# Null values placed by two diagonal copies, and their products moved into the wait for normalised tokens, in a three-layer block on eight cores

## The chip, the cores and the metric

One Trainium2 chip, all eight cores. The same program runs on every core, each on its own half of the tokens of one sequence (four sequences, two cores each), and no core waits for another. The metric is the device time in microseconds of the slowest core.

## What is computed

`x` is 4 sequences of 1024 tokens, 128 wide. Three layers are added to it one after the other: half of a feed-forward layer with experts, attention, and half of the same feed-forward layer again, each on a layer-normalised `x`. Cut to what matters here, attention is

```python
xn = (x - mu) * rsqrt(var + LN_EPS) * gamma          # 128 wide
q, k, v = xn @ w_q, *split(xn @ w_kv)                # 16 heads of 64
nkv = null_kv.reshape(HEADS, NUM_NULL_KV, 2, 64)     # 2 null keys and 2 null values for each head
k = concatenate([nkv[:, :, 0], k]); v = concatenate([nkv[:, :, 1], v])
q = l2norm(q) * q_scale; k = l2norm(k) * k_scale
sim = q @ k.T * 8.0 + alibi; sim = where(causal, sim, -max)
out = softmax(sim) @ v
return out.reshape(b, n, 1024) @ w_out
```

The null keys and null values depend on the inputs alone, not on the tokens. Since a null value enters the result as probability times value times `w_out`, the kernel multiplies the null values of all heads by `w_out` once, ahead of the first scores.

## The kernel before

A core holds 1024 tokens in 8 tiles of 128: 4 of its own (the queries) and 4 that serve as keys only. The first feed-forward layer runs over all 8 tiles, attention and the second feed-forward layer give results for the own 4. Attention goes over 8 pairs of heads. The engines run side by side and meet at semaphores. The order of the steps on each engine is written out in four long tables (`PE_ORDER`, `ACT_ORDER`, `DVE_ORDER`, `POOL_ORDER`); a step is named by kind and pair, so `QO2.1` is the projection of own tile 2 for pair 1, `QX` a projection of key tiles, `C0.0` the transposes of the normalised queries of pair 0, `S` scores, `PV` probabilities times values, and `NV.0` the step with the null products.

Ahead of the tables stands an opening that is the same for every pair (TensorE from line 946, ScalarE from 1036, VectorE from 1220, POOL 748 and 749). In order of time:

- POOL clears `null_keys` (L748) and `nvb`, the buffer of placed null values (L749). `nvb` has 1024 columns: 8 pairs, 4 repeats (one for each own tile), 32 columns (8 pairs by 2 heads by 2 null values). It lies in the second half of `prob[3]`, the probabilities of own tile 3, which are not needed yet; the first half holds `zn`, the normalised tokens.
- TensorE turns the null keys and values into `outT` (L946, L947). ScalarE copies the keys into place (L1040), TensorE multiplies them by `wqT` (L950, 16 instructions, two for each fp32 product), then makes six products of the identity to keep its clock up (`keep_clock`, L82, 12 instructions).
- VectorE computes mean, variance and an inverse root of the variance in eight small steps (L74, L1221, L1222, L42 to L51), then its four tiles of `zn` (L1227). ScalarE centres the other four (L1044) as soon as the negated mean is there, and scales them (L1060) when the root is.
- Between centring and scaling ScalarE places the null values of pairs 0 to 3 into `nvb`, two copies of 64x8 for each pair (L1052), and those of pairs 4 to 7 later, after the high halves of the tokens.
- TensorE turns `zn` (L956), keeps its clock with six more products (L82), while ScalarE makes the high half `xh` (L1067) and VectorE the low half `xl` (L1234).
- Then the tables begin: projections of pair 0 and of pair 1 (L904 to L906), and `NV.0`, which is `null_part`: a wait for `nvb_ready`, eight products of `nvb` with `wo` into the last quarter of `outT` (L936, 16 instructions), and twelve products of tokens with null keys (L941 to L943). After it `QO2.2`, `QX1.2` and `C0.0` (L915), which waits for `unit`, the normalised vectors of pair 0 (VectorE and POOL, L738).
- ScalarE copies the projections of pair 0 (L1011, L1025), VectorE squares them (L1154), sums the squares (L1143), takes the inverse root and normalises (L738). When `NV.0` is done ScalarE copies `null_raw` (L1088) and writes `nvo` (L1090), which the first `PV` and the last output step need.

The granted clock of TensorE has two levels in these records, 1.00 (2.4 GHz) and 0.50 (1.2 GHz).

Of the kernel before, what the change touches and what calls it, by code (L numbers as in the profile page):

```python
# [20 lines left out]
P = 128  # L21
# [57 lines left out]
def keep_clock(nc, ident, out, products):  # L79

    for _ in range(products):
        nc.tensor.matmul(out, ident[:, :], ident[:, :], start=True, stop=True)  # L82
# [476 lines left out]
def attention(nc, x, ident, small, wh, wl, dist, shared, bn, bn_next):  # L559

    gcol, nk, wo, wqT = small
    slope_neg, key_scale, null_bias, blk, nkn = shared
    ROWS, _, DH = nk.shape
    HP = wo.shape[1]
    NULL = 2
    NK = x.shape[1]
    SLOTS = NK // 2
# [3 lines left out]
    with ExitStack() as ctx:  # L571
# [35 lines left out]
        prob = [sb(f"prob{t}", [P, 2, wide(t)]) for t in range(SLOTS)]  # L607
        probT = [sb(f"probT{t}", [P, 2, wide(t)]) for t in range(SLOTS)]
# [16 lines left out]
        scaled = tile_vectors[0][:, 0:SLOTS, :]  # L625

        zn = prob[SLOTS - 1][:, 0, :].rearrange("p (t d) -> p t d", t=NK)
        nvb = prob[SLOTS - 1][:, 1, :].rearrange("p (m s c) -> p m s c", m=HP, s=4)

        ring = [ctx.enter_context(nc.psum_tensor(f"a_ring{k}", [P, 4 * P], F32)) for k in range(RING)]  # L630
        outT = ctx.enter_context(nc.psum_tensor("a_outT", [P, 4 * P], F32))
# [18 lines left out]
        nvb_zeroed = sem("nvb_zeroed")  # L650
        nvb_ready = sem("nvb_ready")
# [79 lines left out]
        spare = next(k for k in range(RING) if k not in turning and k != idle)  # L731
# [15 lines left out]
        def _(pool):  # L747
            nc.gpsimd.memset(null_keys[:, :, :], 0.0).then_inc(null_keys_zeroed, 1)  # L748
            nc.gpsimd.memset(nvb, 0.0).then_inc(nvb_zeroed, 1)  # L749
            for s, pair in pool_order:  # L750
# [30 lines left out]
                if s[0] == "NA":  # L781
                    _, t, h, c = last_shift(pair)

                    wait_freed(pool, ("S", t, c), pair, h)
                    nc.gpsimd.tensor_tensor(null_arg[:, :, :, :], neg_max[r][:, :, :].unsqueeze(3).to_broadcast([P, SLOTS, 2, NULL]), null_neg[r][:, :, :, :], ALU.subtract).then_inc(null_arg_ready, 1)
# [10 lines left out]
        def _(pe):  # L796
# [35 lines left out]
            def run(s, pair):  # L832
                r = pair % 2
                if s[0] == "S":
                    _, t, c = s

                    for g in range(1 + chunks(t)):
                        emptied(("C", g), pair)
                    first, end = 4 * P * c, min(4 * P * (c + 1), wide(t))
                    both = [fill_bank(s, pair, h) for h in range(2)]  # L840
                    tile = slice(P * t, P * t + P)
                    for h in range(2):
                        nc.tensor.matmul(both[h][1][:, 0:end - first], qh[r][own[h], tile], kh[r][own[h], first:end], start=True, stop=False)  # L843
                    for h in range(2):
                        nc.tensor.matmul(both[h][1][:, 0:end - first], qh[r][own[h], tile], kl[r][own[h], first:end], start=False, stop=False)  # L845
                    for h in range(2):
                        nc.tensor.matmul(both[h][1][:, 0:end - first], ql[r][own[h], tile], kh[r][own[h], first:end], start=False, stop=True).then_inc(full[both[h][0]], 1)  # L847
# [60 lines left out]
                if s[0] == "NV":  # L908
                    null_part()
# [21 lines left out]

            def null_part():

                pe.wait_ge(nvb_ready, 1)
                for m in range(HP):
                    ins = nc.tensor.matmul(outT[:, 3 * P:4 * P], nvb[:, m, :, :], wo[:, m, :], start=(m == 0), stop=(m == HP - 1))  # L936
                width = 2 * NULL * HP
                for t in range(SLOTS):
                    c = slice(2 * P * t, 2 * P * t + P)
                    out = outT[:, width * t:width * (t + 1)]  # L940
                    nc.tensor.matmul(out, xh[:, c], null_wh[:, :], start=True, stop=False)  # L941
                    nc.tensor.matmul(out, xh[:, c], null_wl[:, :], start=False, stop=False)
                    ins = nc.tensor.matmul(out, xl[:, c], null_wh[:, :], start=False, stop=True)  # L943
                ins.then_inc(null_products, 1)
# [4 lines left out]
            for m in range(HP):  # L949
                ins = nc.tensor.matmul(ring[idle][:, 4 * m:4 * m + 4], wqT[:, m, :], null_keys[:, m, :], start=True, stop=True)  # L950
            ins.then_inc(null_w_full, 1)
            keep_clock(nc, ident, ring[spare][:, 0:P], 6)
            for q in range(NK // 4):
                pe.wait_ge(zn_ready[q], 1)
                for t in range(4):
                    ins = nc.tensor.transpose(ring[turning[q]][:, P * t:P * t + P], zn[:, 4 * q + t, :], ident[:, :])  # L956
# [18 lines left out]
        def _(act):  # L975
            def run(s, pair):
                r = pair % 2
                if s[0] == "Tc":
                    _, t, h, g = s
                    wait_full(act, ("T", t, h, g), pair)  # L980
                    k, bank = bank_of(("T", t, h, g))
                    c, e = 4 * P * g, min(4 * P * (g + 1), wide(t))
                    nc.scalar.copy(probT[t][:, h, c:e], bank[:, 0:e - c]).then_inc(freed[k], 1)  # L983
# [55 lines left out]
            for h in range(2):  # L1039
                ins = nc.scalar.copy(null_keys[own[h], :, NULL * h:NULL * h + NULL], keys[own[h], :, h, :])  # L1040
            ins.then_inc(null_keys_ready, 1)
            act.wait_ge(nm_ready, 1)
            for t in range(NK // 2, NK):
                ins = nc.scalar.activation(zn[:, t, :], x[:, t, :], ACT.Identity, bias=nm[:, t - NK // 2:t - NK // 2 + 1])  # L1044
            ins.then_inc(zn_centred, 1)
            act.wait_ge(nvb_zeroed, 1)
            values = outT[:, 2 * P:2 * P + ROWS].rearrange("p (h c) -> p h c", c=4)[:, :, 1:4:2]

            def place_values(m):

                for h in range(2):
                    ins = nc.scalar.copy(nvb[DH * h:DH * h + DH, m, :, 4 * m + 2 * h:4 * m + 2 * h + 2], values[DH * h:DH * h + DH, 2 * m + h, :].unsqueeze(1).to_broadcast([DH, 4, 2]))  # L1052
                return ins

            for m in range(HP // 2):
                place_values(m)
            act.wait_ge(zn_centred, 1)
            act.wait_ge(rstd_ready, 1)
            for t in range(NK // 2, NK):
                ins = nc.scalar.activation(zn[:, t, :], zn[:, t, :], ACT.Copy, scale=rstd[:, t:t + 1])  # L1060
# [3 lines left out]
            for q in range(2):  # L1064
                act.wait_ge(zT_full, q + 1)

                nc.scalar.activation(in_key_order(xh, q), by_slot(ring[turning[q]]), ACT.Copy, scale=gcol[:, 0:1]).then_inc(high_made, 1)  # L1067
            for m in range(HP // 2, HP):
                ins = place_values(m)
            ins.then_inc(nvb_ready, 1)  # L1070

            def scale_last_head(act):

# [10 lines left out]
            for s, pair in act_order:  # L1084
                run(s, pair)
                if s[0] == "NV":
                    act.wait_ge(null_products, 1)
                    nc.scalar.copy(null_raw[:, :, :, :, :], outT[:, 0:P].rearrange("p (t m h c) -> p t m h c", t=SLOTS, m=HP, h=2)).then_inc(null_raw_ready, 1)  # L1088
                    for t in range(4):
                        ins = nc.scalar.activation(nvo[:, t, :], outT[:, 3 * P:4 * P], ACT.Copy, scale=blk[:, t:t + 1])  # L1090
# [150 lines left out]
def build(nc, d, out):  # L1241
# [8 lines left out]
    with ExitStack() as ctx:  # L1250
# [167 lines left out]
        with nc.sbuf_tensor("w_all", [P, HP + 1, 3, P], F32) as w_all, nc.sbuf_tensor("hb1", [P, NE, ES // NE, N // GROUP], F32) as hb1:  # L1418
            ffn(nc, x, TILES, ident, tie, weights, (choice_loaded, experts_loaded), "f1_", hb1, hb_zeroed, opening, bn_next=bn_a)
        attention(nc, x, ident, (gcol, nk, wo, wqT), wh, wl, dist, (slope_neg, key_scale, null_bias, blk, nkn), bn_a, bn_2)  # L1420

        def store(sp, x_added):
# [74 lines left out]
```

## Time and profile before

| what | value |
|---|---|
| three timed runs | 257.15, 258.86, 258.15 us; median 258.15 |
| profiled execution | 256.81 us |
| its slowest core, 7, from first to last instruction | 255.0 us |
| the fastest core, 6 | 250.3 us |
| busy on core 7: TensorE, VectorE, ScalarE, POOL | 236.6, 189.4, 160.1, 98.1 us |
| first feed-forward layer, attention, second feed-forward layer on core 7 (first instruction of attention 48.4, last `PV` copy 220.5) | 48, 172, 35 us |

A profile is one execution. Its times count from the first instruction of the core that is looked at, so the same step stands at another time on another core. In a row of the timeline the first number is the start and the second the length of a run of like instructions, and the brackets give the idle time ahead of it and what ended that. A matmul's length includes its drain, so two in a row overlap.

### The profile page before, as it was taken

The numbers are of one execution on the slowest core, as the hardware profiler recorded it, in microseconds if no ns is written. First come the engines' busy times: TensorE is split into PE (matmuls) and PEld (weight loads), VectorE is DVE, ScalarE is ACT, GpSimd is POOL, SyncE is SP. The second block draws the span as 40 slices with busy tenths as digits, with TensorE's granted clock in tenths as the row PEclk, the third lists the DMA queues.
The fourth block names the chain that finished last, engine by engine and source line by source line (L and its number), as shares of the span: only waits on it lengthen the run. The fifth ranks groups of instructions, "written<-read, shape, count | busy, mean of one in ns | idle before, by whom it ended". The sixth has DMA issues, their size and how long they took to land. (4 is left out here: it accounts for less than half of the span.)

```text
span 255.0 us, 7503 instructions; the slowest of 8 cores (250.3 to 255.0 us)
## 1 busy us (share of the span) xinstructions
PE 236.6 (93%) x2845; PEld 210.6 (83%) x2845; DVE 189.4 (74%) x523; ACT 160.1 (63%) x423; POOL 98.1 (38%) x261
## 2 busy tenths in 40 slices
PE   6988969899798999999999999999999999977995
PEld 6956868789786988989988988988979889765893
DVE  4466545857869789988969799788989798365443
ACT  2424853286567959948949948948948768314321
POOL 8701756100839466564147237549046001000000
PEclk9999979979989999999999999999999999999999
DMA  6998440000000000000000000000000000000001
GB/s 148 295 326 293 101 155 0 4 0 3 0 0 1 3 1 3 1 3 1 3 3 0 3 3 3 4 0 3 0 3 3 1 3 0 3 0 4 4 3 44
DMA packets 3220, 9.06 MB, mean 36 GB/s; under 512 B 496, under 2 KB 2416, under 8 KB 2800
## 3 DMA queue, kind: packets, MB, share of 16 engines
q1 hardware_dynamic: 3184, 8.58, 11.1%
q8 instruction: 23, 0.38, 0.6%
q14 instruction: 13, 0.11, 0.1%
HBM read 8.31 MB, written 0.26 MB: 34 GB/s over the span
## 5 line engine op out<-in xcount | busy, mean ns | idle before, releaser
L990 ACT ACTIVATE a_prob<-a_prob,a_neg_max 128x1024 f32<-128x1024 f32 (+3 forms) x64 | 53.3, 837 | 23.4 <-DVE a_neg_max L1118 23.4
L1118 DVE CUSTOM_DVE_ANT_0 a_prob<-a_ring,dist,a_null_min 128x512 f32<-128x512 f32 (+1 forms) x64 | 44.7, 740 | 8.1 <-PE a_ring L847 7.6
L855 PE MATMUL a_ring<-ident,a_prob 128*128 128x128 f32 x320 | 42.8, 275 | 0.0
L873 PE MATMUL a_outT<-a_probT,a_v 128*64 128x128 f32 x640 | 38.9, 275 | 0.0
L873 PEld LDWEIGHTS a_outT<-a_probT,a_v 128*64 128x64 f32 x640 | 34.6, 137 | 4.2 <-issue 3.2
L855 PEld LDWEIGHTS a_ring<-ident,a_prob 128*128 128x128 f32 x320 | 35.5, 140 | 2.9 <-issue 1.7
L762 POOL TENSOR_TENSOR a_square<-a_vectors 128x512 f32<-128x512 f32 x21 | 21.6, 1040 | 24.7 <-ACT a_vectors L1011 17.1
L983 ACT COPY a_probT<-a_ring 128x512 f32<-128x512 f32 (+1 forms) x56 | 27.7, 554 | 4.1 <-PE a_ring L855 3.9
L82 PE MATMUL f_ps<-ident 128*128 128x128 f32 x150 | 22.8, 306 | 4.1 <-POOL ident L1333 2.2
L82 PEld LDWEIGHTS f_ps<-ident 128*128 128x128 f32 x150 | 20.7, 216 | 5.7 <-POOL ident L1333 2.2
L904 PE MATMUL a_ring<-wh,a_xh 128*128 128x256 f32 (+2 forms) x72 | 24.5, 341 | 0.0
L1104 DVE COPY a_probT<-a_ring 128x512 f32<-128x512 f32 (+1 forms) x40 | 22.1, 575 | 2.9 <-PE a_ring L855 2.6
L738 POOL TENSOR_TENSOR a_unit<-a_vectors,a_rnorm 128x512 f32<-128x512 f32 x22 | 22.5, 1043 | 1.7 <-POOLq L68 1.1
L906 PE MATMUL a_ring<-wh,a_xl 128*128 128x256 f32 (+2 forms) x72 | 22.0, 306 | 0.0
L905 PE MATMUL a_ring<-wl,a_xh 128*128 128x256 f32 (+2 forms) x72 | 22.0, 306 | 0.0
L1118 DVE CUSTOM_DVE_ANT_0 a_prob<-a_ring,dist,a_half_min 128x512 f32<-128x512 f32 (+1 forms) x32 | 20.8, 672 | 1.3 <-PE a_ring L847 0.9
L843 PE MATMUL a_ring<-a_kh,a_qh 64*128 64x512 f32 (+1 forms) x96 | 19.9, 409 | 0.7 <-DVE a_neg_max L1118 0.5
L261 PE MATMUL f_ps<-hb,w 128*128 128x128 f32 x128 | 17.4, 295 | 3.0 <-issue 2.5
L261 PEld LDWEIGHTS f_ps<-hb,w 128*128 128x128 f32 x128 | 16.1, 206 | 3.6 <-issue 2.5
L847 PE MATMUL a_ring<-a_kh,a_ql 64*128 64x512 f32 (+1 forms) x96 | 17.3, 352 | 0.0
L845 PE MATMUL a_ring<-a_kl,a_qh 64*128 64x512 f32 (+1 forms) x96 | 17.3, 352 | 0.0
L339 DVE TENSOR_TENSOR f_R<-f_ps,b 128x256 f32<-128x256 f32 (+1 forms) x15 | 8.2, 550 | 11.5 <-PE f_ps L261 11.4
(183 smaller groups left out, 467.3 us busy)
## 6 DMA issues: line engine op xcount, KB each, us to landing
w<-in_W SPq DMA_DIRECT2D x2, 2048.0 KB, 12.4
w_all<-in_w_qkv SPq DMA_DIRECT2D x1, 1728.0 KB, 20.8
x<-in_x SPq DMA_DIRECT2D x2, 256.0 KB, 3.3
wo<-in_w_out SPq DMA_DIRECT2D x1, 512.0 KB, 5.2
wqT<-in_w_qT SPq DMA_DIRECT2D x1, 512.0 KB, 6.7
dist<-in_dist SPq DMA_DIRECT2D x1, 512.0 KB, 8.0
out_x<-x SPq DMA_DIRECT2D x2, 128.0 KB, 1.9
small<-in_small SPq DMA_DIRECT2D x1, 69.5 KB, 3.6
```

What stands on the lines that cost most here:

```text
L82: nc.tensor.matmul(out, ident[:, :], ident[:, :], start=True, stop=True)
L261: ins = nc.tensor.matmul(r_bank(j)[:, P * k:P * k + P], w2[:, e, :], h, start=True, stop=True)
L738: ops.tensor_tensor(unit[:, g, :, :, :], vectors[pair % 2][:, g, :, :, :], rnorm[:, g, :, :].unsqueeze(3).to_broadcast([P, 4, 2, DH]), ALU ...
L855: ins = nc.tensor.transpose(bank[:, P * (j % 4):P * (j % 4) + P], prob[t][:, h, P * j:P * j + P], ident[:, :])
L873: ins = nc.tensor.matmul(outT[own[h], P * t:P * t + P], v[pair % 3][:, j, own[h]], probT[t][:, h, P * j:P * j + P], start=(j == 0), stop=( ...
L904: nc.tensor.matmul(out, xh[:, c], high, start=True, stop=False)
L905: nc.tensor.matmul(out, xh[:, c], low, start=False, stop=False)
L906: ins = nc.tensor.matmul(out, xl[:, c], high, start=False, stop=True)
L983: nc.scalar.copy(probT[t][:, h, c:e], bank[:, 0:e - c]).then_inc(freed[k], 1)
L990: nc.scalar.activation(p, p, ACT.Exp, bias=neg_max[a][:, t, h:h + 1], scale=-1.0, accum_out=row_sum[a][:, t, h:h + 1]).then_inc(exp_done[t ...
L1104: nc.vector.tensor_copy(probT[t][:, h, c:e], bank[:, 0:e - c]).then_inc(freed[k], 1)
L1118: nc.vector.tensor_tensor_reduce(out=prob[t][:, h, first:end], in0=bank[:, 0:end - first], in1=dist[:, N - wide(t) + first:N - wide(t) + e ...
```

## The change

The buffer of placed null values moves from the second half of `prob[3]` to `probT[3]`, the turned probabilities of own tile 3, seen flat. Pair m's values of head h stand at columns 128 m + 32 s + 4 m + 2 h for repeat s, which is 132 m + 32 s + 2 h, so with a row length of 132 all eight pairs of one head are one regular pattern of 8 by 4 by 2, and one copy of 64x64 places them. Two copies (one for each head of the pairs) take the place of sixteen. They stand ahead of the centring of `zn` and wait for POOL's clearing there. On TensorE the eight products with `wo` leave `null_part` and take the place of the six clock-keeping products after the null keys, with the wait for `nvb_ready` ahead of them.

```diff
-        nvb = prob[SLOTS - 1][:, 1, :].rearrange("p (m s c) -> p m s c", m=HP, s=4)
+        nvb_flat = probT[SLOTS - 1][:, :, :].rearrange("p h c -> p (h c)")
+        nvb = nvb_flat[:, 0:HP * P].rearrange("p (m s c) -> p m s c", m=HP, s=4)
+        nvb_diagonal = nvb_flat[:, 0:HP * (P + 4)].rearrange("p (m r) -> p m r", m=HP)[:, :, 0:P].rearrange("p m (s w) -> p m s w", s=4)
...
             def null_part():
 
-                pe.wait_ge(nvb_ready, 1)
-                for m in range(HP):
-                    ins = nc.tensor.matmul(outT[:, 3 * P:4 * P], nvb[:, m, :, :], wo[:, m, :], start=(m == 0), stop=(m == HP - 1))
                 width = 2 * NULL * HP
...
             ins.then_inc(null_w_full, 1)
-            keep_clock(nc, ident, ring[spare][:, 0:P], 6)
+            pe.wait_ge(nvb_ready, 1)
+            for m in range(HP):
+                nc.tensor.matmul(outT[:, 3 * P:4 * P], nvb[:, m, :, :], wo[:, m, :], start=(m == 0), stop=(m == HP - 1))
             for q in range(NK // 4):
                 pe.wait_ge(zn_ready[q], 1)
...
             ins.then_inc(null_keys_ready, 1)
+            act.wait_ge(nvb_zeroed, 1)
+            values = outT[:, 2 * P:2 * P + ROWS].rearrange("p (m h c) -> p m h c", h=2, c=4)[:, :, :, 1:4:2]
+            for h in range(2):
+
+                ins = nc.scalar.copy(nvb_diagonal[DH * h:DH * h + DH, :, :, 2 * h:2 * h + 2], values[DH * h:DH * h + DH, :, h, :].unsqueeze(2).to_broadcast([DH, HP, 4, 2]))
+            ins.then_inc(nvb_ready, 1)
             act.wait_ge(nm_ready, 1)
...
             ins.then_inc(zn_centred, 1)
-            act.wait_ge(nvb_zeroed, 1)
-            values = outT[:, 2 * P:2 * P + ROWS].rearrange("p (h c) -> p h c", c=4)[:, :, 1:4:2]
-
-            def place_values(m):
-
-                for h in range(2):
-                    ins = nc.scalar.copy(nvb[DH * h:DH * h + DH, m, :, 4 * m + 2 * h:4 * m + 2 * h + 2], values[DH * h:DH * h + DH, 2 * m + h, :].unsqueeze(1).to_broadcast([DH, 4, 2]))
-                return ins
-
-            for m in range(HP // 2):
-                place_values(m)
             act.wait_ge(zn_centred, 1)
...
-            for m in range(HP // 2, HP):
-                ins = place_values(m)
-            ins.then_inc(nvb_ready, 1)
```

## Rows read from the trace of the kernel before

**Rows 1.** Cores: span and mean granted clock of four cores.

```profile
core 0: 253.7 us, clock 0.987
...
core 2: 253.1 us, clock 0.987
...
core 5: 250.6 us, clock 1.000
...
core 7: 255.0 us, clock 0.980
```

**Rows 2.** Timeline of TensorE on core 7: start, length, what [idle before, releaser].

```profile
49.22 1.95 PE L950 MATMUL a_ring<-a_null_keys,wqT 128*128 128x4 f32 x16 [0.44 <-ACT a_null_keys L1040]
51.02 1.86 PE L82 MATMUL a_ring<-ident 128*128 128x128 f32 x12
53.39 1.97 PE L956 MATMUL a_ring<-ident,a_prob 128*128 128x128 f32 x8 [0.51 <-DVE a_prob L1227]
...
63.01 1.95 PE L936 MATMUL a_outT<-wo,a_prob 128*128 128x128 f32 x16
64.71 0.26 PE L941 MATMUL a_outT<-a_null_wh,a_xh 128*128 128x32 f32 x1
...
67.26 0.28 PE L906 MATMUL a_ring<-wh,a_xl 128*128 128x256 f32 x1
69.09 1.00 PE L915 MATMUL a_ring<-ident,a_unit 128*128 128x128 f32 x4 [1.55 <-DVE a_unit L738]
...
74.45 0.50 PE L843 MATMUL a_ring<-a_kh,a_qh 64*128 64x512 f32 x2
```

**Rows 3.** Timeline of VectorE on core 7.

```profile
52.22 1.12 DVE L1227 TENSOR_SCALAR a_prob<-x,a_mv,a_rstd 128x128 f32<-128x128 f32 x4 [0.24 <-DVEq L39]
...
67.46 2.20 DVE L738 TENSOR_TENSOR a_unit<-a_vectors,a_rnorm 128x512 f32<-128x512 f32 x2 [0.24 <-DVEq L39]
```

**Rows 4.** Timeline of TensorE on core 5, whose clock never fell.

```profile
46.73 0.24 PE L946 MATMUL a_outT<-ident,nkn 64*128 64x64 f32 x1 [0.37 <-PEq L117]
...
66.34 0.66 PE L915 MATMUL a_ring<-ident,a_unit 128*128 128x128 f32 x4 [1.55 <-DVE a_unit L738]
...
70.14 0.50 PE L843 MATMUL a_ring<-a_kh,a_qh 64*128 64x512 f32 x2
```

**Rows 5.** Timeline of ScalarE on core 7.

```profile
48.82 0.35 ACT L1040 COPY a_null_keys<-a_outT 64x16 f32<-64x16 f32 x2 [4.24 <-PE a_outT L947]
49.54 1.28 ACT L1044 ACTIVATE a_prob<-x,a_nm 128x128 f32<-128x128 f32 x4 [0.38 <-DVE a_nm L1222]
50.84 1.37 ACT L1052 COPY a_prob<-a_outT 64x8 f32<-64x8 f32 x8
52.22 1.28 ACT L1060 ACTIVATE a_prob<-a_prob,a_rstd 128x128 f32<-128x128 f32 x4
...
55.98 1.35 ACT L1052 COPY a_prob<-a_outT 64x8 f32<-64x8 f32 x8
...
59.62 0.37 ACT L1025 COPY a_vectors<-a_ring 128x256 f32<-128x256 f32 x1 [0.30 <-PE a_ring L906]
```

**Rows 6.** Timeline of POOL on core 7.

```profile
48.49 0.95 POOL L749 MEMSET a_prob<- 128x1024 f32 x1
```

**Rows 7.** One stretch after C0.0, cores 0, 2, 5, 7: busy by engine, PEclk (granted clock), DMA.

```profile
69.30:71.30 2.00, 2.00 (x11) 2.00 (x11) 1.41 (x3) 0.45 (x2) 0.32 (x2) 0.50 0.00 0
...
69.30:71.30 2.00, 2.00 (x19) 2.00 (x18) 2.00 (x3) 1.55 (x5) 0.11 (x1) 1.00 0.00 0
...
69.30:71.30 2.00, 2.00 (x15) 1.69 (x16) 1.50 (x4) 2.00 (x9) 1.11 (x5) 1.00 0.00 0
...
69.30:71.30 2.00, 2.00 (x11) 2.00 (x10) 2.00 (x3) 1.28 (x4) 0.44 (x1) 0.50 0.00 0
```

**Rows 8.** Timeline of TensorE in the first feed-forward layer, core 7 and core 0.

```profile
35.71 3.95 PE L261 MATMUL f_ps<-hb,w 128*128 128x128 f32 x22 [2.46 <-issue]
...
35.69 2.61 PE L261 MATMUL f_ps<-hb,w 128*128 128x128 f32 x22 [2.47 <-issue]
```

## Prediction

> **What bounds the kernel now.** I read the cores first, then the timeline of each engine from the end of the feed-forward layer to the first scores, and last the granted clock of several cores side by side. The page's chain of waits only reaches back into the last feed-forward layer, so it says nothing of the stage that changes. The profiled execution took 256.81 us, 1.80 more than the 255.01 us of its slowest core, core 7 [rows 1]. The three timed runs have a median of 258.15, 1.34 us (0.5%) above it. I work out a difference on the profiled execution and add it to the median.
>
> Two waits matter. The first is attention's wait for normalised tokens: TensorE ends its eight key products and six clock-keeping products, then turns zn at 53.39 after 0.51 us idle, released by VectorE's a_prob [rows 2] (zn lies in prob[3]). The second comes 13 us later: TensorE does the eight null-value products (L936, 63.01), the null-key products (L941 to L943, 64.71) and nine products of three projection tiles, the last starting at 67.26, and then sits 1.55 us until the first transposes of `unit` (L915, C0.0) at 69.09, released by VectorE's normalisation L738 [rows 2, 3]. VectorE has no such hole: its squares, sums, inverse root and normalisation follow the projections of pair 0, and none of that reads a null value. All eight cores have this 1.55 us wait before C0.0; core 5 is shown [rows 4].
>
> **The change, part by part.** *ScalarE, the copies removed.* Eight 64x8 copies went between the centring and scaling of zn (50.84, 1.37 us) and eight after the high halves of the tokens (55.98, 1.35 us) [rows 5], 2.72 us in all. The first eight are hidden: scaling begins at 52.22, and VectorE, which has only to end the inverse root itself, begins its own part of zn at 52.22 too [rows 3, 5]. With the copies gone ScalarE waits for the same root: 0. The second eight delay the copies of pair 0's projections a little, but by the last of these (L1025, 59.62) ScalarE has idled 0.30 us for TensorE's L906 [rows 5], and VectorE's sum needs that last one. So again 0; at most 1.35 if ScalarE were late there.
>
> *ScalarE, the copies added.* There are two copies of 64x64. The trace has none of this size. The nearest below is 64x16 (two in 0.35 us), the nearest above 128x256 (0.37 us for one) [rows 5], so the two take 0.35 to 0.74 us; I take 0.4, near the smaller. They wait for POOL's clearing of 1024 columns, which is over at 48.49 + 0.95 = 49.44 [rows 6], and stand ahead of centring, which began at 49.54. Queued behind them are centring, the scaling and the copy of null_wh. Centring then ends at about 49.5 + 0.4 + 1.28 = 51.2, against a root that is there by 52.2. The slack is 1.0 us, so this costs 0; with the upper bound it is still 0.7 us early.
>
> *TensorE, the wait for tokens.* Six keeping products (12 instructions, two for each product) go, eight null-value products (16) come in. L936 goes from 63.01 to 64.71 for 16, or 0.106 us each [rows 2]. They wait for nvb_ready at about 49.9 to 50.2, while TensorE is busy with key products until 51.02, so the added wait holds nothing: behind it in TensorE's queue stand the turning of zn and all projections. At full clock 51.02 + 1.70 = 52.72, ahead of 53.39. On core 7 the clock is down by then (12 keeping instructions took 1.86 us, where 16 such products at 63.01 took 1.95) and four more at half rate are 0.85: 51.02 + 1.72 + 0.85 = 53.6 at worst, 0.2 us late. On a core whose clock fell before 51.02 the whole 0.85 would be late. Bounds: 0 to +0.85; below nothing if the extra work keeps a clock up. I take 0, since the slowest core has 0.51 us of idle to put it in.
>
> *TensorE, null_part.* 1.70 us of products leave the stretch from 63.01. The null-key products and the three projection tiles move up by that, and TensorE reaches the wait for C0.0 at about 65.8. What is late next is the same VectorE normalisation at the same time, so the wait grows from 1.55 to 3.25 us and the saved 1.70 us is gone. On ScalarE, null_raw and nvo (behind null_products) come 1.7 us earlier and nobody waits for them before L738's result. Moving the buffer from prob[3] to probT[3] changes no length: 1024 columns are cleared either way.
>
> *The clock after the longer wait.* This is the only cost that I can see. After the 1.55 us wait the granted clock is 0.50 (the 1.2 GHz level) on cores 0 and 7 and 1.00 on the other six, of which cores 2 and 5 are shown [rows 7]. The price is read from C0.0 to the first scores (L843): 74.45 - 69.09 = 5.36 us on core 7, 70.14 - 66.34 = 3.80 on core 5 [rows 2, 4]. That is 1.56 us, and it stays to the end: 255.0 - 69.09 = 185.9 against 250.6 - 66.34 = 184.3, or 1.6 [rows 1, 2, 4]. Length alone does not settle it: before L261 in the first feed-forward layer cores 7 and 0 waited 2.46 and 2.47 us, and only core 7's run of 22 then took 3.95 us where core 0's took 2.61 [rows 8]. With 3.25 us, twice the idle share, I expect most cores to pay. A core that has paid pays nothing new unless a second low stretch follows the first. If each core pays once, core 7 stays at 255.0, core 0 at 253.7, core 2 comes to 253.1 + 1.6 = 254.7 and core 5 to 252.2 [rows 1, 7]: the slowest core gains nothing, so +0. If the stretch begins inside the longer wait and another follows, up to 1.6 more falls on the slowest. Between 0 and 1.6 no row decides, so I take the middle, 0.8.
>
> The Trainium skill (TensorE: Matmul & The Clock Gate, section "Why this matters for your kernels") warns that an idle gap between matmul bursts of about the new length brings the lower clock. By that rule all eight cores fall and the sum is the same +0 to +1.6; the trace agrees only in part, since two cores fell after the 1.55 us gap already [rows 4, 7].
>
> **Sum.** Copies 0, buffer 0, wait for tokens 0, null_part 0, clock +0.8: 256.81 becomes 257.6, and on the median 258.15 + 0.8 = 258.95 us (+0.3%).
>
> **The rivals.** *A: the 1.70 us arrive.* If the eight products stood on the path, the time would be 258.15 - 1.7 = 256.45, and with the second eight copies' 1.35 on the path as well 255.1. For it: TensorE works without a break from 63.01 up to the wait. Against: the wait before C0.0 names VectorE, on every core, and ScalarE idles before the last copy that VectorE needs [rows 2, 5].
>
> *B: the clock stays down twice on the slowest core.* The place is C0.0 and the stretch after it, the price 1.6 us for each further low stretch: 258.15 + 1.6 = 259.75 if the slowest core had paid one already, 258.15 + 3.2 = 261.35 if it had paid none. It decides where the slowest core's clock falls while TensorE still waits for L738 and a second low stretch follows the first. For it: the wait doubles. Against: six of eight cores kept 1.00 after 1.55 us, and the slowest had fallen already. Only its upper case is over 1%.
>
> *C: the tokens come late.* If the copies ahead of centring, or 16 products at half rate, delay zn by up to 0.85, the time is 258.15 + 0.85 = 259.0 by this alone. For it: core 7's clock is low there. Against: 1.0 and 0.51 us of slack.
>
> *D: the products do not stand in the wait as said*, since nvb_ready comes after 51.02 and TensorE idles with no keeping products. It needs the two copies to take over 1.5 us, twice the upper bound. A fall there would cost the same 1.6: 259.75.
>
> **How the numbers follow.** My forecast, C0.0 unmoved and the clock between one and two payments, has 0.62, with a range of its own from 257.9 to 259.9. A has 0.13, B 0.18, C 0.04, D 0.03. The range reaches toward A's 256.45 and B's 261.35 and leaves out about one in ten at each end: 257.0 to 260.9. A measurement here tells about 1% from no change, that is below 255.57 or above 260.73. Only A with the copies on the path goes below: 0.04. Above go two thirds of B, its upper case: 0.12. Within 1%: 0.84.
>
> **What would show each step.** Right: L936 begins at about 2.5 us after L946 on each core, the turning of zn still waits for VectorE, the wait before C0.0 is about 3.2 us and names L738, the distance from L946 to C0.0 is unchanged on a core with full clock (19.61 us on core 5: 66.34 less 46.73 [rows 4]), and more than two of eight cores show 0.50 after C0.0. Wrong: C0.0 comes earlier by more than 0.5 us against L946 (A), zn's turning comes later (C, D), or the clock after C0.0 is 1.00 on most cores, which would leave no loss at all.

## Result and the profile after

The changed kernel takes 259.82 us (median of 20 runs) where the kernel before takes 257.98 (20 runs beside them): a ratio of 1.0072 with a 95% interval of 1.0049 to 1.0096. That is 1.9 us more (0.0072 of 258), 1.3 to 2.5 by the interval. It is below the 1% that the prediction set as its bound, but it is a loss and not nothing. The profiled execution took 258.21 us, 1.4 more than that of the kernel before.

The views are read in the same order as before. First the cores: the answer to [rows 1], now with all eight.

```profile
core 0: 254.7 us, clock 0.979
core 1: 253.1 us, clock 0.984
core 2: 256.4 us, clock 0.979
core 3: 252.7 us, clock 0.979
core 4: 252.6 us, clock 0.986
core 5: 254.4 us, clock 0.985
core 6: 255.6 us, clock 0.978
core 7: 253.3 us, clock 0.980
```

No core is at 1.000 any more; the best mean clock is 0.986, where core 5 of before had 1.000 [rows 1]. The slowest core is now core 2. Its TensorE, from the turning of the null keys to the first scores, answers to [rows 2]; some lines have moved (L945 was L946, L949 was L950, L953 was L936, L957 was L956, L917 was L915, L845 was L843, L740 was L738):

```profile
49.84 0.24 PE L945 MATMUL a_outT<-ident,nkn 64*128 64x64 f32 x1 [0.38 <-PEq L117]
50.58 1.95 PE L949 MATMUL a_ring<-a_null_keys,wqT 128*128 128x4 f32 x16 [0.44 <-ACT a_null_keys L1041]
52.39 2.03 PE L953 MATMUL a_outT<-wo,a_probT 128*128 128x128 f32 x16
54.76 1.09 PE L957 MATMUL a_ring<-ident,a_prob 128*128 128x128 f32 x8 [0.34 <-DVE a_prob L1220]
...
69.45 1.12 PE L917 MATMUL a_ring<-ident,a_unit 128*128 128x128 f32 x4 [3.35 <-DVE a_unit L740]
...
75.69 0.50 PE L845 MATMUL a_ring<-a_kh,a_qh 64*128 64x512 f32 x2
```

Three things are to be seen. The null-value products (L953, 16 instructions) follow the key products without a wait, 2.55 us after L945, and the turning of zn still waits 0.34 us for VectorE: the products fit where they were put. C0.0 (L917) comes at 69.45 - 49.84 = 19.61 us after L945, the distance that core 5 of before had [rows 4]: the 1.70 us that left the stretch did not move it. The wait has grown instead, from 1.55 us [rows 2] to 3.35, with the same releaser. And from C0.0 to the first scores it is 75.69 - 69.45 = 6.24 us, where before it was 5.36 on core 7 [rows 2] and 3.80 on core 5 [rows 4].

ScalarE on core 2, the answer to [rows 5]:

```profile
50.83 0.43 ACT L1047 COPY a_probT<-a_outT 64x64 f32<-64x64 f32 x2 [0.31 <-POOL a_probT L751]
51.29 1.28 ACT L1051 ACTIVATE a_prob<-x,a_nm 128x128 f32<-128x128 f32 x4
...
53.59 1.28 ACT L1056 ACTIVATE a_prob<-a_prob,a_rstd 128x128 f32<-128x128 f32 x4 [1.02 <-DVEq L1218]
```

The two copies take 0.43 us; centring ends at 52.57 and ScalarE then idles 1.02 us for the inverse root, where the first eight small copies had filled that time.

What is left is the clock. First core 2, whose loss is of the kind that six of the eight cores have (columns as in [rows 7]; the number behind POOL's is the granted clock):

```profile
67.00:68.00 1.00, 0.00 (x0) 0.00 (x0) 0.61 (x3) 0.00 (x0) 0.40 (x2) 0.99 0.00 0
68.00:70.00 2.00, 0.55 (x3) 0.55 (x4) 2.00 (x3) 0.57 (x3) 1.82 (x3) 0.50 0.00 0
70.00:72.00 2.00, 2.00 (x11) 2.00 (x10) 2.00 (x3) 0.94 (x3) 0.10 (x1) 0.50 0.00 0
72.00:74.00 2.00, 2.00 (x11) 2.00 (x10) 0.90 (x3) 1.09 (x2) 0.88 (x4) 0.50 0.00 0
74.00:75.00 1.00, 1.00 (x5) 1.00 (x5) 0.90 (x3) 1.00 (x5) 0.57 (x3) 0.60 0.00 0
75.00:76.00 1.00, 1.00 (x7) 0.73 (x7) 0.14 (x2) 0.99 (x5) 0.57 (x3) 1.00 0.00 0
```

The clock falls to the 1.2 GHz level at about 68, while TensorE still waits, and comes back at about 74.8: 6.8 us. Core 4 has half of that, and core 7 too:

```profile
67.00:69.00 2.00, 2.00 (x11) 2.00 (x10) 2.00 (x3) 1.13 (x3) 0.29 (x1) 0.50 0.00 0
69.00:70.00 1.00, 1.00 (x7) 1.00 (x6) 0.56 (x2) 0.07 (x1) 0.21 (x1) 0.50 0.00 0
70.00:72.00 2.00, 2.00 (x13) 1.76 (x11) 1.35 (x3) 2.00 (x6) 1.14 (x5) 0.98 0.00 0
```

Core 4 passed C0.0 at 66.64 and was back at full clock at about 70. The end tells the price. From C0.0 to the end of the span it was 184.3 to 184.5 us on six cores of before and 185.9 on cores 0 and 7; now it is 187.0 to 187.3 on the six cores with the long stretch (256.4 - 69.45 on core 2) and 185.9 and 186.1 on cores 4 and 7. The mean over eight cores went from 184.8 to 186.9, by 2.1 us, about the 1.9 us that the kernel lost. The stretch ahead of it, from the null keys to C0.0, has no part in that: its mean over the eight cores is 20.5 us before and 20.2 now.

The Trainium skill (TensorE: Matmul & The Clock Gate, section "Why this matters for your kernels") warns of idle gaps between matmul bursts longer than about 3 us. The trace agrees for the changed kernel: 3.35 us, and all eight cores fell. A gap under that length was no safeguard here: in the kernel before two of eight fell right behind a wait of 1.55 us [rows 2, 7].

### The profile page after: what moved, and what is told of

Same layout as the page of the kernel before. It is cut to its first block and busy times, and to the rows that moved or that the text cites. A ratio compares the mean times of both kernels' runs of the same rounds, so it can differ in the third digit from the quotient of the medians.

```text
span 256.4 us, 7465 instructions; the slowest of 8 cores (252.6 to 256.4 us)
## 1 busy us (share of the span) xinstructions
PE 234.8 (92%) x2833; PEld 208.8 (81%) x2833; DVE 189.8 (74%) x523; ACT 158.0 (62%) x409; POOL 97.9 (38%) x261
## 5 line engine op out<-in xcount | busy, mean ns | idle before, releaser
L82 PE MATMUL f_ps<-ident 128*128 128x128 f32 x150 | 22.2, 301 | 4.1 <-POOL ident L1326 2.2
L82 PEld LDWEIGHTS f_ps<-ident 128*128 128x128 f32 x150 | 20.2, 210 | 5.7 <-POOL ident L1326 2.2
L740 POOL TENSOR_TENSOR a_unit<-a_vectors,a_rnorm 128x512 f32<-128x512 f32 x22 | 22.5, 1044 | 1.7 <-POOLq L68 1.1
L845 PE MATMUL a_ring<-a_kh,a_qh 64*128 64x512 f32 (+1 forms) x96 | 20.0, 409 | 0.7 <-DVE a_neg_max L1111 0.5
L917 PE MATMUL a_ring<-ident,a_unit 128*128 128x128 f32 x96 | 15.2, 292 | 3.4 <-DVE a_unit L740 3.4
## 6 DMA issues: line engine op xcount, KB each, us to landing
w_all<-in_w_qkv SPq DMA_DIRECT2D x1, 1728.0 KB, 20.5
```

Of the source, the lines that this page charges most:

```text
L740: ops.tensor_tensor(unit[:, g, :, :, :], vectors[pair % 2][:, g, :, :, :], rnorm[:, g, :, :].unsqueeze(3).to_broadcast([P, 4, 2, DH]), ALU ...
```

## The experiments

Two theories stood at the start. *Clock*: the whole loss is the lower clock after the longer wait, and nothing else of the change costs anything. *Place*: the copies, the new buffer or the products in the tokens' wait cost something themselves. A third question came from the VectorE rows: what holds C0.0, and can the time won in the wait be had after all? The twelve kernels were run in three groups of four, and each ratio is to the kernel before in the same group on the same chip; below 1 is faster than before. e7 has 6 runs and e9 has 9, the others 12 or 13.

| kernel | median us | ratio | 95% interval |
|---|---|---|---|
| changed | 259.82 | 1.0072 | 1.0049 to 1.0096 |
| e1: changed, 8 products in the wait | 257.18 | 0.9978 | 0.9949 to 1.0007 |
| e2: changed, 14 products in the wait | 258.32 | 1.0004 | 0.9970 to 1.0037 |
| e3: copies and buffer alone | 258.41 | 0.9995 | 0.9964 to 1.0025 |
| e4: before, without seven null-value products | 260.27 | 1.0062 | 1.0025 to 1.0099 |
| e5: before, POOL's squares later | 259.77 | 1.0050 | 1.0023 to 1.0077 |
| e6: changed, POOL's squares later | 261.14 | 1.0104 | 1.0068 to 1.0140 |
| e7: changed, products in both waits | 255.84 | 0.9903 | 0.9875 to 0.9930 |
| e8: e6 with products in both waits | 258.43 | 0.9992 | 0.9958 to 1.0027 |
| e9: before, products in both waits | 256.11 | 0.9926 | 0.9896 to 0.9956 |
| e10: before, normalisation ahead of squares | 259.57 | 1.0041 | 1.0008 to 1.0074 |
| e11: changed, normalisation ahead of squares | 258.81 | 1.0034 | 1.0002 to 1.0066 |
| e12: e11 with products in both waits | 257.67 | 0.9994 | 0.9961 to 1.0028 |

**e1_fill8: eight identity products ahead of the wait for C0.0.** Everything of the change stays; only TensorE has something to do for 1.7 us of the 3.35.

```diff
-                    pe.wait_ge(normed[g], pair + 1)
                     k, bank = fill_bank(s, pair)
+                    if (g, pair) == (0, 0):
+                        keep_clock(nc, ident, bank[:, 0:P], 8)
+                    pe.wait_ge(normed[g], pair + 1)
```

> The changed kernel with eight products of the identity issued on TensorE after the last projection tiles and ahead of the wait for C0.0, so that the wait is filled as far as the eight null-value products filled it before. Clock theory (the whole loss is the lower granted clock after the longer wait): the idle wait is back at about 1.6 us, some two to four of eight cores fall once after C0.0, no stretch of twice the length, ratio to the kernel before 0.997 to 1.003. Path theory (the copies ahead of the centring or the new place of the buffer cost the time): the ratio stays at 1.005 to 1.010. Neither moves C0.0 against L945 on a core with full clock: 19.6 us.

TensorE on core 0:

```profile
66.19 1.95 PE L82 MATMUL a_ring<-ident 128*128 128x128 f32 x16
...
69.70 0.66 PE L919 MATMUL a_ring<-ident,a_unit 128*128 128x128 f32 x4 [1.56 <-DVE a_unit L740]
...
73.49 0.50 PE L845 MATMUL a_ring<-a_kh,a_qh 64*128 64x512 f32 x2
```

The wait is back at 1.56 us, C0.0's four instructions take 0.66 us (1.12 in the changed kernel), the scores follow 73.49 - 69.70 = 3.79 us later, and from C0.0 to the end it is 184.3 us on all eight cores. The loss is gone. One thing came out otherwise: some cores were expected to fall, as two did before after the same 1.55 us, and none did.

**e2_fill14: fourteen products, the wait filled nearly whole.** The same edit with 14 in place of 8.

> The changed kernel with fourteen products of the identity (28 instructions of 0.106 us, 2.97 us) in the wait ahead of C0.0, which leaves about 0.3 us idle. Clock theory: granted clock 1.00 after C0.0 on every core, from C0.0 to the end of the span 184.3 to 184.5 us on all eight, and since two of eight cores fell there before, among them the slowest, a gain on the kernel before: ratio 0.992 to 0.998. Path theory: 1.005 to 1.010, as the filling does nothing for it.

TensorE on core 6, the slowest of that run:

```profile
50.20 0.25 PE L947 MATMUL a_outT<-ident,nkn 64*128 64x64 f32 x1 [0.38 <-PEq L117]
...
53.18 3.76 PE L955 MATMUL a_outT<-wo,a_probT 128*128 128x128 f32 x16
56.73 1.92 PE L959 MATMUL a_ring<-ident,a_prob 128*128 128x128 f32 x8
...
72.50 0.65 PE L919 MATMUL a_ring<-ident,a_unit 128*128 128x128 f32 x4 [0.23 <-DVE a_unit L740]
```

The wait is 0.23 us and C0.0 to the end is 184.3 us on all eight, as expected, but the total didn't get faster: 1.0004, which can't be told from e1's 0.9978. The rows say where the slowest core was late. Its null-value products took 3.76 us (2.03 on core 2 of the changed kernel), so its clock had fallen already in the tokens' wait, zn was turned at 56.73, 6.53 us after the null keys and not 4.92, and C0.0 came 22.30 us after them and not 19.61. That loss lies ahead of the edit; it led to e7. It is not the change's own: in the one profile of each kernel the clock falls in that stretch on four of eight cores before, on three in the changed kernel, on six in e1 and on three in e2.

**e3_copies_only: the copies and the buffer, without the move.** The eight products and their wait are back in `null_part`, the six clock-keeping products back after the key products.

> One part of the change alone: the buffer in probT and the two diagonal copies ahead of the centring, while the eight products are back in null_part and the six clock-keeping products back after the null keys. Clock theory: the wait for C0.0 is 1.55 us again on every core, as before, and the ratio is 0.997 to 1.003. Path theory: 1.005 to 1.010, since the copies and the buffer are all that is left of the change.

TensorE on core 0:

```profile
70.26 0.66 PE L917 MATMUL a_ring<-ident,a_unit 128*128 128x128 f32 x4 [1.55 <-DVE a_unit L740]
```

0.9995, and the wait before C0.0 is 1.55 to 1.58 us. The copies and the buffer cost nothing and bring nothing that can be measured. No core's clock falls after this wait: from C0.0 to the end it is 184.3 to 184.4 us on all eight.

**e4_one_product: the kernel before with less work.** Of the null-value products one stays; the null values of pairs 1 to 7 are missing from the result.

```diff
-                for m in range(HP):
-                    ins = nc.tensor.matmul(outT[:, 3 * P:4 * P], nvb[:, m, :, :], wo[:, m, :], start=(m == 0), stop=(m == HP - 1))
+                ins = nc.tensor.matmul(outT[:, 3 * P:4 * P], nvb[:, 0, :, :], wo[:, 0, :], start=True, stop=True)
```

> The kernel before, with sixteen copies and its old buffer, but only one of the eight null-value products computed (the null values of pairs 1 to 7 are left out of the result); nothing else is moved. Clock theory: the wait for C0.0 grows from 1.55 to about 3.0 us (seven products of 0.21 us), most cores fall after it, some of them for twice the length, and the ratio is 1.004 to 1.010 although 1.5 us of work is gone. Path theory: 0.994 to 1.000, as work is taken away and nothing is added.

TensorE on core 4:

```profile
69.74 1.12 PE L915 MATMUL a_ring<-ident,a_unit 128*128 128x128 f32 x4 [3.13 <-DVE a_unit L738]
```

Fourteen instructions fewer than before, in the same place, with no new copy and no new wait, and the kernel is 0.62% slower. The wait is 3.13 us, all eight cores fall to 0.50 in it or right behind it, six of them for the long stretch (186.9 to 187.4 us from C0.0 to the end) and two for the short one (185.9). With e1 and e3 this settles it: taking work out of the stretch ahead of C0.0 is enough to make the loss, filling the wait again undoes it, and what was put elsewhere has no part that can be measured.

**e5 and e6: what holds C0.0?** In [rows 3] VectorE's normalisation comes last. The changed kernel's VectorE and POOL on core 2 show why it comes no earlier:

```profile
63.97 0.18 DVE L45 SCALAR_TENSOR_TENSOR a_rnorm<-a_tmp,a_rnorm 128x24 f32<-128x24 f32 x1 [0.15 <-DVEq L39]
64.30 0.87 DVE L48 SCALAR_TENSOR_TENSOR a_tmp<-a_rnorm 128x24 f32<-128x24 f32 x1
65.32 0.93 DVE L49 TENSOR_TENSOR a_tmp<-a_tmp,a_norm 128x24 f32<-128x24 f32 x1
66.40 0.85 DVE L50 SCALAR_TENSOR_TENSOR a_tmp<-a_tmp 128x24 f32<-128x24 f32 x1
...
67.82 2.20 DVE L740 TENSOR_TENSOR a_unit<-a_vectors,a_rnorm 128x512 f32<-128x512 f32 x2 [0.24 <-DVEq L39]
```

```profile
64.10 3.11 POOL L764 TENSOR_TENSOR a_square<-a_vectors 128x512 f32<-128x512 f32 x3 [13.30 <-ACT a_vectors L1012]
```

Steps of the inverse root take 0.18 us each, but three of them take 0.85 to 0.93: those that stand beside POOL's three squares of pair 1, and each ends about where one of the three squares (1.04 us each) ends. The edit holds POOL's squares back until the root is done, in the kernel before (e5) and in the changed one (e6). *Chain*: C0.0 comes about 2 us earlier and so does the rest. *Rival*: pair 1's squares are needed just as much, and the time is lost there.

```diff
+                    if (g, pair) == (0, 1):
+                        pool.wait_ge(inverse_norms, 1)
```

> The kernel before, with one added wait: POOL starts its squares of pair 1 (L762) only when VectorE has the inverse norms of pair 0, so that they no longer lie beside VectorE's last root steps (L48 to L50, 0.88, 0.93 and 0.85 us there, 0.17 to 0.18 in the first root). Chain theory (VectorE's norm chain alone sets C0.0): these steps fall to about 0.18 us each, the chain is 2.1 us shorter, and C0.0 comes when TensorE is through its own work, at about 18.0 us after L946 in place of 19.6, with no wait left; ratio 0.992 to 0.997. Rival (POOL's squares, now 1.3 us later, take the chain's place: the sum L1163 and the transposes C2.0 wait for them): C0.0 comes earlier but the first scores do not, ratio 0.998 to 1.004.

> The same added wait in the changed kernel. Chain theory: C0.0 at about 17.5 us after L945, since TensorE is 1.7 us earlier there than in e5 and VectorE is the later one again; the wait before C0.0 is 1.2 us, few cores fall after it, ratio to the kernel before 0.990 to 0.996 and 0.2 to 0.8 us below e5: with the shorter chain the moved products pay a part of their 1.7 us. Rival (POOL's squares late): C0.0 at 17.5 but C2.0 and the first scores no earlier than in e5, ratio as e5 or above.

e5, core 1, first TensorE, then VectorE, then POOL:

```profile
63.05 0.60 PE L917 MATMUL a_ring<-ident,a_unit 128*128 128x128 f32 x4
...
66.55 1.64 PE L917 MATMUL a_ring<-ident,a_unit 128*128 128x128 f32 x8 [2.19 <-ACT a_vectors L1013]
...
70.80 0.51 PE L845 MATMUL a_ring<-a_kh,a_qh 64*128 64x512 f32 x2
```

```profile
59.61 0.18 DVE L48 SCALAR_TENSOR_TENSOR a_tmp<-a_rnorm 128x24 f32<-128x24 f32 x1
...
61.03 3.02 DVE L738 TENSOR_TENSOR a_unit<-a_vectors,a_rnorm 128x512 f32<-128x512 f32 x2 [0.24 <-DVEq L39]
```

```profile
61.02 3.93 POOL L764 TENSOR_TENSOR a_square<-a_vectors 128x512 f32<-128x512 f32 x3 [14.91 <-DVEq L1173]
64.91 1.04 POOL L738 TENSOR_TENSOR a_unit<-a_vectors,a_rnorm 128x512 f32<-128x512 f32 x1
```

The first half of the chain theory held: the root steps are back at 0.18 us, and C0.0 comes 17.91 us after the null keys, 1.7 earlier. The second half fell. POOL's part of the normalisation stands behind its squares, which now begin only when the root is done (61.02) and end at 64.95; a ScalarE copy waits for that part, and TensorE waits 2.19 us at the next transposes (66.55) instead of at C0.0. There the clock falls, and the first scores come 7.75 us after C0.0 (3.80 on core 5 of before). e5 lost 0.5%, e6 1.0%.

**e10 and e11: the other order, without a wait.** POOL's part of the normalisation goes ahead of its squares, in the written-out order alone; e10 is the kernel before, e11 the changed one.

```diff
-    SQ0.1 SQ1.1 SQ2.1 NM2.0 NU.0 NW.1 NM1.1 NM0.1 SQ0.2 NM2.1 NU.1 SQ2.2 SQ1.2 NA.0 SQ1.3 NW.2 NU.2 TS.0 NM1.2 SQ2.3
+    NM2.0 SQ0.1 SQ1.1 SQ2.1 NU.0 NW.1 NM1.1 NM0.1 SQ0.2 NM2.1 NU.1 SQ2.2 SQ1.2 NA.0 SQ1.3 NW.2 NU.2 TS.0 NM1.2 SQ2.3
```

> The kernel before with one step of POOL's order moved: its normalisation NM2.0 (L738, which waits for VectorE's inverse norms) stands ahead of the squares of pair 1 and not behind them, with no wait added. In e5 the late NM2.0 took the place of VectorE's chain, by ScalarE's copy of pair 2 and the bank of C1.0. Chain theory: root steps of 0.18 us, C0.0 at 17.9 us after L946 as in e5, no wait at C1.0 over 0.5 us, first scores 1.5 us earlier than before (21.9 after L946, not 23.4), ratio 0.992 to 0.997. Rival (the squares, now 1.1 us later still, hold VectorE's sum L1163 and the low halves behind it): first scores no earlier than 23.4, ratio 0.998 or more.

> The same order of POOL in the changed kernel. Chain theory: C0.0 at 17.5 us after L945 with a wait of 1.25 us before it; the moved products pay 0.4 us against e10, less what cores pay that fall after the wait: ratio 0.990 to 0.998. Rival (as for e10): first scores no earlier than 23.4 after L945, ratio 1.000 or more.

e10, VectorE and TensorE on core 0:

```profile
61.07 0.18 DVE L48 SCALAR_TENSOR_TENSOR a_tmp<-a_rnorm 128x24 f32<-128x24 f32 x1
...
67.54 1.75 DVE L1163 TENSOR_REDUCE a_norm<-a_square 128x24 f32<-128x1536 f32 x1 [2.03 <-POOL a_square L762]
```

```profile
64.51 0.60 PE L915 MATMUL a_ring<-ident,a_unit 128*128 128x128 f32 x4
...
70.73 0.50 PE L843 MATMUL a_ring<-a_kh,a_qh 64*128 64x512 f32 x2 [2.45 <-DVE a_kl L1182]
```

C0.0 is early again (17.91 us after the null keys in e10 and 17.51 in e11, on the cores whose clock held in the tokens' wait; on core 0 of e10, shown here, it had not, and C0.0 comes at 18.55) and the time is lost one step later: VectorE's sum of pair 1 waits 2.03 us for the squares, its low halves come behind that, and TensorE waits 2.45 us for them at the first scores. These stand 24.1 us after the null keys on the cores whose clock held (23.4 before). So C0.0 can be had 1.7 to 2.1 us earlier, and neither order let the kernel have it: the first scores need the squares too, through VectorE's sum and the low halves behind it, and squares put later end later.

**e7_fill8_tokens and e9_before_fills: products in both waits.** e7 is e1 with five more identity products where the clock fell in e2: three ahead of the wait for the placed null keys, one after the third and one after the sixth key product. e9 is the kernel before with these five and seven ahead of C0.0, and nothing of the change. If e7 gains and e9 does not, the change makes the room; if both gain, the filling does it.

```diff
+        keep_clock(nc, ident, ring[spare][:, 0:P], 3)
         pe.wait_ge(null_keys_ready, 1)
...
+            if m in (2, 5):
+                keep_clock(nc, ident, ring[spare][:, 0:P], 1)
```

> The changed kernel with eight products of the identity ahead of C0.0 (as in e1) and five more around the key products (three in the wait for the null keys, one each after the third and the sixth key product), in the wait for normalised tokens. Clock theory: the falls that are left in e1 and e2 begin in the wait for tokens, where the key products have four columns each; with five products more they become rare, so that L906 stands 7.1 us after L945 on nearly all cores (1.0 to 2.7 more on three to six of them in the runs so far), and the ratio is 0.992 to 0.998. Rival: the added products push the turning of zn back by up to 0.5 us on every core and the falls stay, ratio 0.999 to 1.004.

> The kernel before, with nothing of the change, but with the five products around the key products (as in e7) and seven products of the identity in its 1.55 us wait for C0.0. Clock theory: the gain of e7 is that of the filling alone, the change adds nothing to it, so C0.0 stands 19.6 us after L946 and the ratio is 0.987 to 0.994 as in e7. Rival (the change does give something where the clock is held): the ratio is 0.997 or more, or over 0.5 us above e7.

e7, TensorE on core 4, its slowest, then its windows around C0.0:

```profile
50.41 0.24 PE L947 MATMUL a_outT<-ident,nkn 64*128 64x64 f32 x1 [0.38 <-PEq L117]
...
53.57 2.03 PE L958 MATMUL a_outT<-wo,a_probT 128*128 128x128 f32 x16
...
70.08 0.66 PE L919 MATMUL a_ring<-ident,a_unit 128*128 128x128 f32 x4 [1.56 <-DVE a_unit L740]
```

```profile
67.00:69.00 2.00, 1.52 (x14) 1.33 (x12) 1.58 (x3) 0.00 (x0) 1.40 (x2) 1.00 0.00 0
69.00:71.00 2.00, 0.92 (x8) 0.92 (x9) 2.00 (x3) 0.94 (x4) 1.55 (x3) 1.00 0.00 0
```

e9, TensorE on core 5, its slowest:

```profile
70.10 0.66 PE L917 MATMUL a_ring<-ident,a_unit 128*128 128x128 f32 x4
...
73.88 0.50 PE L843 MATMUL a_ring<-a_kh,a_qh 64*128 64x512 f32 x2
```

e7 is 0.97% faster than the kernel before and, by the two ratios, 1.7% faster than the changed one (0.9903 over 1.0072): it beats both. The null-value products take 2.03 us, the first projection comes 7.19 us after the null keys on seven of the eight cores (core 6, which fell in the tokens' stretch, took 8.82), and from C0.0 to the end it is 184.3 us on all eight. In e9, too, a single core falls in the tokens' stretch. And e9, with nothing of the change, gains 0.74%, and the two intervals overlap, so the filling is enough for the gain. What the change adds to it can't be told from nothing.

**e8_all and e12_normalise_first_fills: everything together.** e8 is e6, and e12 is e11, each with four products ahead of C0.0 and the five around the key products.

> The changed kernel with all three: POOL's added wait, four products of the identity in the shorter wait for C0.0, and the five around the key products. Chain and clock theory together: C0.0 at 17.5 us after L945 on most cores, granted clock 1.00 after it on all, ratio 0.984 to 0.992. Rival (the squares or the added products take the place of what goes): 0.995 or more.

> The changed kernel with POOL's new order, four products of the identity ahead of C0.0 and the five around the key products. Chain and clock theory together: C0.0 at 17.5 to 17.6 us after L945, first scores at 21.4, no low clock after C0.0, ratio 0.980 to 0.988. Rival: the squares or a wait behind C0.0 take the place, and the clock falls there as in e8: 0.992 or more.

Neither beats e7: 0.9992 and 0.9994. C0.0 comes 17.57 and 17.58 us after the null keys on seven of eight cores, but the first scores follow 7.7 to 8.6 us and 6.62 us later, and the clock falls behind C0.0 on all eight cores, in e8 ahead of the first scores and in e12 0.3 to 1.5 us behind them.

## Why the prediction came out as it did

- **The 1.70 us of products** went into the wait as forecast: 1.55 became 3.35 us (forecast 3.25), the releaser is the same normalisation, and C0.0 stayed at 19.61 us. Rival A, in which the time arrives, is out: e4 takes the same products away and loses.
- **The copies and the buffer** were put at 0, and e3's 0.9995 (0.9964 to 1.0025) bears that out. The two copies were put at 0.4 us and took 0.43; ScalarE still idled 1.02 us ahead of the scaling.
- **The products in the tokens' wait** were put at 0, with up to 0.85 where the clock is low. On core 2 they cost nothing. Rival C's mechanism is seen on cores 3 and 7, where zn is turned 6.04 and 6.44 us after the null keys and not 4.92 (before, 5.67 on core 3), but neither is the slowest core of the profile (252.7 and 253.3 us). Over eight cores C0.0 comes no later after the null keys than before (20.2 and 20.5 us in the mean), so the term was right for the time and not for every core. Rival D didn't happen: L953 follows without a wait.
- **The clock term is the step that missed.** Its reason held, and the price of one short stretch was right: forecast 1.6 us, measured 1.6 and 1.8 (185.9 and 186.1 on cores 4 and 7, against 184.3). Its size was put at 0.8, the middle between one more payment on the slowest core and none, because I expected most cores to pay once. Six of eight had the clock down twice as long: 187.0 to 187.3 against 184.3, or 2.7 to 3.0 us. The term measured 1.9 us. What happened on those six is what rival B describes (the clock falls while TensorE still waits, and a second low stretch follows). The closeness of B's lower case, 259.75, to the measured 259.82 is luck: it priced a core that had paid one stretch and pays one more, and six of the eight cores of before had paid none. The forecast's own range, to 259.9, just held the time, but its middle stood for half a payment more. The second stretch cost less than the first: 2.8 and not 3.2 for both; on core 2 some 1.5 of the 6.8 us passed while TensorE still waited.
- **The argument that the slowest core "had fallen already"** and so pays nothing new was the weak place. Which core is slowest changes from execution to execution. Core 2 is it in this profile because it came to the null keys later than any other, at 49.84, and it then paid the long stretch: 186.95 us from C0.0 to the end, where core 7 of before had 185.91. Between these two slowest cores that part differs by 1.0 us and not by the mean 2.1, since core 7 of before had paid one short stretch there and 1.0 us ahead of it (its C0.0 stands 20.61 us after its null keys). With six cores of eight paying the long stretch, there is hardly a core left that can be late without it.

Still open: why none of eight cores fell after 1.56 us of waiting in e1, nor in e7, when two of eight did after 1.55 in the kernel before. What stands ahead of the wait differs in e1 and e7 (eight identity products), but not in e3, which has the products of the kernel before ahead of a wait of the same length and none of whose cores fell either. So the two of eight may be chance, and one profile of each doesn't settle it. The wait in the first feed-forward layer [rows 8], which also costs some cores a low stretch, was not tried.

## What to carry to other kernels

Taking work off an engine ahead of a wait that another engine ends brings nothing by itself, and it can cost: here 1.7 us less work on TensorE cost 1.9 us through the clock (e4 shows it alone), and cheap products in its place gave it back (e1). Ask of a stretch with a wait at its end not only what is late next but what the idle engine does to its own clock, and price two low stretches on end as well as one. When a filling helps the changed kernel, try the same filling on the kernel before: here it was worth the gain by itself, as far as the intervals can tell (e7 0.9903, e9 0.9926).

## What the runs showed of the hardware

- At waits of the same 3.35 us the low level of the clock came in stretches of about 3.4 us (cores 4 and 7, where it began just behind C0.0) and of twice that, 6.8 us (six cores, where it began while TensorE still waited).
- Between the null keys and the turning of zn the clock fell on two to six of eight cores in each of the ten kernels without the five identity products (128 columns) around the key products (4 columns), and on one of eight in each of the four with them (e7, e8, e9, e12).
- Small VectorE steps beside POOL's products of two inputs took 0.85 to 0.93 us in place of 0.18, ending about where a POOL instruction ended. The Trainium skill (SBUF — State Buffer, section "Who interferes with whom") says that a VectorE instruction with two inputs in SBUF contends with a GpSimd instruction that reads SBUF, as its second input comes through a read interface that the two share, and it calls the shared pair an exclusive lock. These rows agree. In e5 both sides lost: VectorE's L738 took 3.02 us beside the squares and not 2.20, and the squares 3.93 and not 3.11. The 2.20 us are no time of VectorE alone, since POOL's part of the normalisation stands beside them, so these rows don't tell whether the two took strict turns.
